# A graph network kernel: TensorE's loop over source blocks takes two blocks a turn instead of sixteen

### Which function is being tuned?

```python
ef  = concat([x[src], x[dst], edge_attr])            # 200000 x 258
h   = relu(batch_norm(ef @ W1 + b1))                 # 200000 x 128
out = scatter(h @ W2 + b2, src) / (counts + 1) + x
x   = layer_norm(x + out)
for W, b in three convolutions:                      # relu after the first two
    h = scatter((h @ W)[src] * norm, dst) + b
x   = layer_norm(x + h)
```

### What does the change do?

TensorE's call of `each_block` passes 2 where it passed 16. The loop then has 24 turns of two blocks instead of 3 turns of sixteen. ScalarE's and VectorE's loops stay as they are.

```diff
@@ -1371,7 +1371,7 @@
                                 sums(b, u, g - 3)
                             elif not (isinstance(b, int) and b == 0):
                                 sums(b - 1, 1 - u, 10 + g)
-                    each_block(pe, one_block, 16)
+                    each_block(pe, one_block, 2)
                     for g in (10, 11, 12):
                         sums(B - 1, (B - 1) % 2, g)
```

### What did one profiled run look like?

The page is one execution under the profiler, slowest core; times in us unless marked ns, Lnnn a source line. Parts: engine busy times, 40 slices in busy tenths (PEclk is TensorE's granted clock), DMA queues, the critical chain, the costliest instruction groups (busy, mean ns, idle before and its releaser), DMA issues.

```text
span 3859.9 us, 102290 instructions
## 1 busy us (share of the span) xinstructions
PE 3669.5 (95%) x40133; PEld 2581.9 (67%) x40354; DVE 2539.7 (66%) x3609; ACT 1509.6 (39%) x3772; POOL 960.5 (25%) x890
## 2 busy tenths in 40 slices
PE   4699999999999799999999999997999999999999
PEld 3488888888887577777777777774444444454444
DVE  6899999999995599898989898973111111111112
ACT  5355455545554366666666566663000000000000
POOL 0000000000000377676777677720000000000000
PEclk8799999999999899999999999998999999999999
DMA  7122232232224655555555555544666566656664
GB/s 239 53 88 83 94 91 86 83 98 87 86 83 163 104 156 154 163 159 151 159 157 157 149 158 158 157 148 134 199 196 195 194 195 199 198 190 206 207 208 134
DMA packets 433687, 571.30 MB, mean 148 GB/s; under 512 B 198688, under 2 KB 358313, under 8 KB 426569
## 3 DMA queue, kind: packets, MB, share of 16 engines
q1 hardware_dynamic: 401768, 510.29, 43.1%
q0 software_dynamic: 25088, 51.43, 4.9%
q10 hardware_dynamic: 6624, 6.42, 0.5%
HBM read 458.48 MB, written 109.53 MB: 147 GB/s over the span
## 4 chain that ended last, share of the span: by engine, by line
PE 91%; DVE 4%; SPq 2%; issue 1%; ACT 1%; DMA 1%; ACTq 0%; DVEq 0%
PE py L1641 30%; PE ph L1345 10%; PE pY L850 10%; PE pSum L1362 10%; PE pbk L911 8%; PE ph L1348 7%; PE pA L837 4%; PE ph L1340 3%; PE pX L842 2%; PE pS L841 1%; PE pbk L888 1%; PE ptr L896 1%; DVE prod_raw L1138 1%; PE pg L1629 1%; PE ph L1323 1%
## 5 line engine op out<-in xcount | busy, mean ns | idle before, releaser
L1294 POOL DMA_INDIRECT q<-pq_dram,chosen x784 | 861.6, 1099 | 397.5 <-issue 201.9
L1641 PE MATMUL py<-ring_raw,p 128*128 128x512 bf16 (+1 forms) x3822 | 784.6, 367 | 18.0 <-DVE dummy L1801 16.1
L1345 PE MATMUL ph<-p,prod_raw 128*128 (+1 forms) x7056 | 684.1, 219 | 19.8 <-DVE prod_raw L1488 12.2
L1641 PEld LDWEIGHTS py<-ring_raw,p 128*128 128x128 bf16 x3822 | 362.4, 98 | 431.8 <-DVE dummy L1801 16.5
L1345 PEld LDWEIGHTS ph<-p,prod_raw 128*128 128x128 bf16 x7056 | 493.4, 98 | 120.7 <-issue 2.6
L1405 ACT ACTIVATE x<-ph 128x512 bf16<-128x512 f32 x588 | 351.8, 598 | 463.2 <-PE ph L1348 335.9
L1348 PE MATMUL ph<-q,prod_raw 128*128 128x128 bf16 x4704 | 521.2, 220 | 0.0
L1362 PE MATMUL pSum<-x,ring_raw 128*128 128x384 bf16 x2401 | 500.4, 328 | 8.0 <-DVE x L1506 7.9
L850 PE MATMUL pY<-p,ring_raw 128*128 128x128 bf16 x7203 | 500.4, 219 | 0.4 <-issue 0.4
L1501 DVE SCALAR_TENSOR_TENSOR ring_raw<-ph,x 128x512 f32<-128x512 f32 x588 | 404.7, 688 | 128.8 <-ACT x L1405 128.8
L1817 DVE TENSOR_TENSOR yt<-py,dinv_row 128x512 f32<-128x512 f32 (+1 forms) x39 | 25.8, 661 | 696.5 <-PE py L1641 696.5
(11 more groups left out here) (329 smaller groups left out, 4293.1 us busy)
## 6 DMA issues: line engine op xcount, KB each, us to landing
ring_raw<-at_dram SPq DMA_DIRECT2D x252, 896.0 KB, 4.8
at_dram<-ring_raw SPq DMA_DIRECT2D x49, 1568.0 KB, 5.6
prod_raw<-lrow_dram SPq DMA_DIRECT2D x147, 384.0 KB
prod_raw<-lrow_dram SPq DMA_DIRECT2D x196, 256.0 KB
prod_raw<-lrow_dram SPq DMA_DIRECT2D x49, 416.0 KB
q<-pq_dram,chosen POOLq DMA_INDIRECT x784
arow_dram<-x SPq DMA_DIRECT2D x147, 73.5 KB
x<-arow_dram SPq DMA_DIRECT2D x147, 54.0 KB
```

What stands on the lines that cost most here:

```text
L1294: nc.gpsimd.indirect_dma_start(q_rows[i][:, k, :], None, pq_rows, bass.IndirectOffsetOnAxis(ap=chosen[u][:, i, k:k + 1], axis=0)).then_inc ...
L1345: last = nc.tensor.matmul(bank[:, k * P:(k + 1) * P], T[q][:, 0, at:at + P], p_b[:, :, m3, :].rearrange("p a d -> p (a d)"), start=False, ...
L1641: last = nc.tensor.matmul(py[par][:, 0:w], g3[c % 2][:, 7 * i + m, k, :], ring[i][:, 0:w // P, m, :], start=i == m == k == 0, stop=i == m ...
```

### How fast was the old version?

| | |
|---|---|
| median of three runs | 3862.35 us |
| the profiled execution's own time | 3861.77 us |
| its span, first to last instruction | 3859.9 us |
| TensorE (PE) busy | 3669.5 us, 95% |
| VectorE (DVE) busy | 2539.7 us, 66% |
| ScalarE (ACT) busy | 1509.6 us, 39% |
| GpSimd (POOL) busy | 960.5 us, 25% |
| mean granted TensorE clock | 0.983 of full speed |

### Faster or slower?

Change in run time: -0.2%.

The change makes the kernel faster by a little: 3855.41 us against 3862.28 us, medians of 20 runs each, 6.9 us less. The ratio is 0.998 with a 95% interval from 0.9973 to 0.9987. The forecast was 3856.4 us, inside a range from 3851 to 3864. Single executions of over 5000 us came up four times in all (5072.06, 5850.00, 6262.13 and 6270.81 us), the last among these 20 of before, and every ratio leaves them out.

A forecast was written before the change was run, and what follows sets the result against it. TensorE's matmul stream was taken to bound phase two. From 3861.8 us, 9.7 us of stalls and clock dip go and 3.7 us of branches come, 3855.8 us; with 0.6 us for the median, 3856.4 us, range 3851 to 3864.

The forecast's parts named there:

- What bounds phase two: TensorE's matmul stream sets phase two's pace: busy 50.17 of 50.65 us a turn of two blocks, VectorE 45.68.
- What the change removes: In TensorE's phase-two loop the two-block body stays; two long branch stalls and the clock's dip go, minus 9.7 us.
- What the change adds: 23 branches back in TensorE's phase-two loop, at 0.16 us each, add 3.7 us.
- the term taken off the first long branch: Sums to next block took 3.90 us; less 3.19 us over a 208 ns branch, 0.71 us are left.
- The sum: Whole kernel: 3861.8 - 9.7 + 3.7 = 3855.8 us; the median lies 0.6 us higher, so 3856.4 us.
- Rival one: Phase two's branches back are covered and cost nothing: gain 9.7 us, 3852.7 us; chance 0.15.
- Rival two: Phase two's two-block body does not stay, 3.35 us a branch back: about 100 us slower, 3963 us; chance 0.05.
- Rival three: Each branch back in phase two costs 0.71 us, its upper bound: 6.6 us slower, 3869 us; chance 0.05.
- Rival four: Clock dips behind phase two's stalls may be absent in timed runs: gain 3.1 us, 3859.2 us; chance 0.15.

The follow-up runs named there:

- six waits: The changed kernel with six waits on already reached semaphores at the end of TensorE's phase-two loop body: 3858.2 us, ratio to before 0.9996.
- the other cut: The changed kernel with its loop ending between a block's first-group matmuls and their sums: 3848.64 us, 0.9968 of before; run again, 3850.76 us, 0.9974.

### Why was the prediction right, and where not?

- **What bounds phase two**, TensorE's stream, held. What held it up at a branch showed in the turns: stalls of 3.2 to 3.4 us on average in three kernels (sixteen, eight and four blocks), with the clock at 0.50 on top, and 0.34 us in the one with six waits.
- **What the change removes** held: the body of two blocks stays (207 to 218 ns, no packet on q8 from 1400 to 2500 us), and the two long branches went, with the dip of the clock. 1174.8 - 1165.0 is 9.8 us, for the 9.7 of the forecast. Phase one's loop was the right row to judge by: 208 ns without packets at a body of about 1500 instructions, and, in the experiment, 7055 ns with 100 packets at three times that.
- **What the change adds** was mis-sized. I put 0.16 us on a branch, and it is 0.07 (50.725 us a turn against the 50.655 of the other cut, each over 20 turns). The step that failed is the term taken off the first long branch, as if a branch without a fetch were the same less 3.19 us. It is not: behind the fetch the head's register work and the first matmuls came more slowly, 0.05 and 0.11 us over an undisturbed boundary, where behind a short branch it is 0.03 and 0.05. The mechanism, an overrun of the four sums' 0.66 us, is what the other cut and the six waits show. Over the 23 branches that is 1.8 us (1166.8 - 1165.0) instead of 3.7, so the loop gave 8.0 us and not 6.0.
- **The sum.** Forecast 5.9 us less, measured 6.9 less in the medians; the loop alone gives 8.0 in the profiles. That the median came within 1 us of the forecast is in part luck: the loop gave 2 us more than its terms said, and what lies outside the loop, which the forecast held still, moved by several us both ways. The changed kernel's 20 times lie between 3849.62 and 3860.86 us, 11 us apart, where those of before are within 6 us. The interval of the ratio, 0.13 to 0.27% less, reaches over the 0.2% on both sides.
- **Rival one**, covered branches, was wrong for this cut, and is right for the other one. **Rival two**, that the body does not stay, is what happens at four blocks a turn (branches of 3349 to 4050 ns, 124 packets on q8), and its price, 3.35 to 6.25 us a branch, holds the 4.7 and 5.3 measured, only at two blocks it does not happen. To lose the gain one fetched branch more than before is enough, not two: 3 x 3.35 = 10.05 us. **Rival three** fell with the price, 0.07 us and not 0.71. **Rival four**'s point, that the clock is chance, is shown by the second profile of before. Its sum for two dips is not: it had a dip at 2.9 us each time, half of 5.8 us at clock 0.50, and the two of that profile were of 3.4 us, which makes 1.7.
- I had said that time going elsewhere was not to be expected, since phases one and three are the same instructions. The profiled execution of the change did lose 6.2 us in phase three, and gained 4.8 ahead of the loop. The 6.2 us were gone in its second profile; of the 4.8 a part came back in every profile with two blocks a turn, and its cause is open. A comparison of two single spans would have hidden or doubled a change of this size; the turns did not.

A kernel that beats both by its turns (50.65 us with no stall) is the one with the other cut: 0.9968 and 0.9974 of before in its two comparisons.

### What carries over to other kernels?

TensorE's loops here are cheap while the body stays on the engine, and each branch back costs a fetch once it does not: 208 ns, of which 0.07 us or nothing showed in a turn, against 3.3 to 7.1 us, and with most of these the clock at 0.50 on top (one and two of two with sixteen blocks, four of five with eight, ten of eleven with four, six of six in phase one). Of the lengths tried, the shortest that does not stay (four blocks, 3909.54 us) is the worst, as it has the most branches that fetch; eight had 3876.55 us and sixteen 3862.28. So either fit the body or unroll so far that few branches are left. Look at the branch's own duration and the packets of the instruction queue, and put the loop's end where the engine has a long run of work queued, not behind a wait (50.65 us a turn against 50.73 here). A change that is worth a few us is read from a part that repeats, not from one span against another.

### What did the runs show that was not expected?

- Fully written out, with no branch back, the 48 blocks were slower by turn (50.80 us) than in the loops (50.65 or 50.73): at the last sums of each block the matmuls come 0.08 us later, where a wait is an instruction of its own.
- Right behind the first fetched branch of before, the same register work and matmuls took about 0.1 us longer than behind one of the kept ones: 0.71 and 1.45 us against 0.69 and 1.39.
- A branch back that has to fetch took 3.3 to 4.1 us in phase two (3349 to 4050 ns with four blocks, 3336 to 3890 with eight, 3402 to 3809 with sixteen), and 7.0 to 7.1 us in phase one.
- The fall of the clock behind a stall of 3 us is not sure: one of two in the first profile of before, both in the second. How long it lasts is not sure either, 3.4 or 6.8 us. The idle times of 1.95 us between convolutions came with one twice in the first profile of the change (6.8 us each), and not at all in its second.
